# New places for the side work of a state-space stage, and a reordered end of that stage

## The edit

Places that stood as numbers in the code become tables, one for the repeated blocks (`PE_AT`, `DVE_AT`, `ACT_AT`, `POOL_AT`, `SP_AT`) and one for the last block (`PE_LAST` and so on), and many of the numbers in them are new. On ScalarE and GpSimd side work can now stand between the parts of a step. The order in which the states are summed has a list of its own. Of the last block's products, (10, 0), (14, 0) and the second half of 15 go to VectorE, where before both halves of 14 and 15 did. At the end of the stage the four groups are turned and projected out back to back, one weight split less stands ahead of the last routing, and the other splits wait until one of the last indirect stores has landed. Cut to the core:

```diff
-        SUM_AT = [7 + k + max(0, 10 - k // 7) for k in range(4 * STATE)]
-        OUT_AT = (((6, 1), (6, 1), (6, 3), (6, 3), (7, 2), (7, 3), (7, 3), (8, 0)),
-                  ((9, 3), (10, 0), (10, 1), (10, 2), (10, 3), (11, 0), (11, 0), (11, 0)))
-        GATE_AT = ((5, 0), (5, 1), (5, 2), (5, 2), (6, 0), (8, 3), (9, 1), (9, 3))
-        LAST_PRODUCTS = 2
-        TAP_AT = (((12, 0), (12, 1), (12, 3)), ((13, 3), (14, 2), (14, 3)), ((15, 0), (15, 1), (16, 2)),
-                  ((16, 3), (17, 0), (17, 1)))
-        PIECE_STEPS = (1, 3, 4, 6, 7, 9, 10, 12)
+PIECE_STEPS = (0, 3, 4, 6, 7, 9, 10, 12)
+PE_AT = {'turn0': (0, 1),
...
+         'out0': ((6, 0), (6, 1), (6, 3), (8, 0), (8, 0), (8, 0), (8, 1), (8, 2)),
+         'out1': ((9, 3), (10, 0), (10, 0), (10, 1), (10, 3), (10, 3), (11, 0), (11, 0)),
...
+         'gate': ((5, 0), (5, 1), (5, 2), (5, 3), (6, 0), (7, 2), (8, 3), (9, 0)),
...
+          'taps': (((11, 3), (11, 3), (12, 2)), ((13, 3), (14, 3), (15, 0)), ((15, 1), (15, 3), (15, 3)),
+                   ((17, 0), (17, 1), (17, 2)))}
...
+DVE_PRODUCTS = {(14, 0): (15, 3), (15, 1): (16, 0), (10, 0): (10, 3)}
+SUM_FINE = (18, 18, 19, 19, 21, 21, 21, 22, 22, 23, 25, 26, 27, 28, 28, 29, 30, 31, 33, 34, 35, 35, 36, 37, 41, 42, 43, 43, 44,
+            44, 45, 46, 46, 48, 48, 48, 48, 50, 52, 53, 54, 55, 55, 56, 57, 58, 58, 59, 61, 62, 62, 64, 64, 67, 67, 69, 69, 69,
+            69, 70, 71, 71, 71, 71)
...
                     turn_group(0)
                     turn_group(1)
-                    ranks()
+                    turn_group(2)
+                    turn_group(3)
                     out_group(0)
-                    turn_group(2)
+                    if PE_LAST["ranks_again"] >= (STATE, 0):
+                        ranks()
                     out_group(1)
-                    turn_group(3)
                     out_group(2)
+                    out_group(3)
                     turn_rows(0)
-                    out_group(3)
...
                     own_low(0)
-                    own_low(1)
                     router_pick(r)
...
-            dve.wait_ge(rows_asked, 1)
-            for m in range(2, 2 * W_LOADS):
+            dve.wait_ge(late_sent, 16)
+            for m in range(1, 2 * W_LOADS):
                 own_low(m)
...
-                    .then_inc(rows_sent[b % 2], 16)
+                    .then_inc(late_sent if (b, m) == LATE else rows_sent[b % 2], 16)
```

More of the change, by code:

```diff
@@ new lines @@
+DVE_AT = {'low_size': (4, 1),
+          'inputs': ((10, 1), (11, 2)),
+          'residual': ((8, 2), (11, 0)),
+          'variance': (11, 1),
+          'add_sizes': ((9, 0), (9, 1), (10, 1), (11, 0)),
+          'pick': (5, 0),
+          'rank': (8, 2),
+          'sum': (9, 0),
+          'invert': (11, 0),
+          'place': (12, 2),
+          'taps': (((11, 3), (11, 3), (12, 2)), ((13, 3), (14, 3), (15, 0)), ((15, 1), (15, 3), (15, 3)),
+                   ((17, 0), (17, 1), (17, 2)))}
@@ new lines @@
+ACT_AT = {'yt_copy': (3, 0),
+          'ssm_out': (3, 0),
+          'turned': ((1, 1), (3, 0)),
+          'z_part': ((4, 1), (5, 0), (6, 3), (7, 1)),
+          'size_exp': (7, 5),
+          'size_log': (7, 5),
+          'xp': ((12, 1), (13, 0), (14, 5), (17, 1)),
+          'ut_out': ((13, 4), (13, 5), (14, 0), (14, 0)),
+          'btok': (5, 1),
+          'silu': (1, 5),
+          'exp': (8, 3),
+          'normed': (13, 5)}
+POOL_AT = {'halo_fix': (0, 3),
+           'spread': (11, 3),
+           'den': (8, 2),
+           'weigh': (10, 3),
+           'member': (4, 2),
+           'sent': (3, 0),
+           'halo_sums': (4, 0),
+           'rstds': (11, 1),
+           'first_sends': ((12, 1), (14, 0), (14, 2), (15, 1)),
+           'last_sends': ((0, 0), (1, 3), (1, 3), (1, 3))}
@@ new lines @@
+SP_AT = {'x_tok': 6, 'store': 13, 'x_t': 7}
+PE_LAST = {'turn0': (0, 0),
+           'turn1': (4, 1),
+           'logits': (4, 3),
+           'ranks': (8, 2),
+           'turn_y': ((2, 2), (2, 2), (2, 3), (4, 0)),
+           'out0': ((6, 1), (6, 1), (6, 3), (6, 3), (7, 3), (8, 0), (8, 0), (8, 1)),
+           'out1': ((9, 3), (9, 3), (10, 1), (10, 1), (10, 3), (10, 3), (11, 0), (11, 0)),
+           'gate': ((5, 0), (7, 2), (8, 2), (9, 0), (9, 0), (11, 3), (12, 1), (12, 3)),
+           'skip': ((5, 0), (6, 2), (9, 2), (11, 2)),
+           'turn_again': ((14, 0), (14, 1)),
+           'logits_again': ((14, 3), (15, 0), (15, 2), (15, 3)),
+           'ranks_again': (16, 0)}
@@ new lines @@
+DVE_LAST = {'residual': ((8, 2), (11, 0)),
+            'variance': (11, 1),
+            'pick': (5, 0),
+            'rank': (8, 2),
+            'sum': (8, 3),
+            'invert': (11, 1),
+            'place': (13, 2),
+            'pick_again': (16, 0),
+            'sum_again': (16, 0),
+            'invert_again': (16, 0),
+            'rank_again': (16, 0),
+            'place_again': (16, 0)}
+ACT_LAST = {'yt_copy': (2, 5),
+            'turned': ((1, 1), (3, 1)),
+            'silu': (2, 1),
+            'exp': (7, 2),
+            'normed': (13, 5),
+            'turned_again': ((14, 0), (15, 4)),
+            'exp_again': (16, 0)}
@@ L124, in bank_counts, with fill @@
 def bank_counts():
-    fills, count = [0] * BANKS, {}
-    for i in range(-2, BLOCKS + 2):
[L128 to L134, removed]
+    place = {u: PE_AT[u] for u in ("turn0", "turn1", "logits", "ranks", "z", "btok")}
+    place.update(out0=PE_AT["out0"][0], out1=PE_AT["out1"][0], ssm=PE_AT["ssm"][0], z2=PE_AT["z"])
+    place.update({f"zc{c}": PE_AT["zc"][c] for c in range(EC)})
+    place.update({f"ut{j}": PE_AT["ut"][j] for j in range(TT)})
+    place.update({f"in{c}": PE_AT["in"][c][0] for c in range(EC)})
+    last = {u: PE_LAST[u] for u in ("turn0", "turn1", "logits", "ranks")}
+    last.update(out0=PE_LAST["out0"][0], out1=PE_LAST["out1"][0])
+    again = {"turn0": PE_LAST["turn_again"][0], "turn1": PE_LAST["turn_again"][1],
+             "logits": PE_LAST["logits_again"][0], "ranks": PE_LAST["ranks_again"]}
+    fills, count = [0] * BANKS, {}
+    def fill(u, b):
+        if b == BLOCKS - 1 and u in BY_GROUP:
+            return
+        if 0 <= b < BLOCKS and u not in (NOT_FIRST if b == 0 else ONLY_FIRST):
+            fills[bank_of(u, b)] += 1
+            count[u, b] = fills[bank_of(u, b)]
+    for i in range(-2, BLOCKS + 2):
+        if i == BLOCKS - 1:
+            both = [(last[u], u, i + BLOCK_OF[u]) for u in last] + [(again[u], u, i - 1) for u in again]
+            for _, u, b in sorted(both, key=lambda x: x[0]):
+                fill(u, b)
+        elif i != BLOCKS:
+            for u in (sorted(BANK_OF, key=place.get) if i >= 0 else BANK_OF):
+                fill(u, i + BLOCK_OF[u])
     return count
@@ L347, in wait_freed, with on_dve, products, wait_product @@
             eng.wait_ge(m_freed[bank_of(use, b)], count[use, b])
+        def on_dve(g, half):
+            b, n = divmod(g, STATE)
+            return b == BLOCKS - 1 and (n, half) in DVE_PRODUCTS
+        def products(g, half):
+            n = g - STATE * (BLOCKS - 1)
+            dve = sum(done <= (n, half) for done in DVE_PRODUCTS)
+            return 2 * g + half + 1 - dve, dve
+        def wait_product(eng, g, half):
+            if on_dve(g, half):
+                eng.wait_ge(dve_hc_done, products(g, half)[1])
+            else:
+                eng.wait_ge(hc_done, products(g, half)[0])
+        def wait_products(eng, g):
+            eng.wait_ge(hc_done, products(g, 1)[0])
+            if products(g, 1)[1]:
+                eng.wait_ge(dve_hc_done, products(g, 1)[1])
         def rows_of(b):
@@ L434, in step @@
                         hand_on(piece)
-                    if n == 5 and back:
+                    if n == SP_AT["x_tok"] and back:
                         if place:
@@ L439, in step @@
                         sp.dma_start(x_tok, d.x_tok[r]).then_inc(xtok_loaded, 16)
-                    if n == 5 and front:
+                    if n == SP_AT["store"] and front:
                         sp.wait_ge(ssm_copied, f + 1)
@@ L448, in step @@
                                      zeros.unsqueeze(1).broadcast_to([P, TOKENS // P + 1, DIM])).then_inc(zeros_stored, 16)
-                    if n == 9 and early and scans:
+                    if n == SP_AT["x_t"] and early and scans:
                         sp.wait_ge(gates_done, i + 1)
@@ L764, in between @@
                     if early:
-                        for c, whens in enumerate(IN_AT):
+                        for c, whens in enumerate(A["in"]):
                             for k, when in enumerate(whens):
-                                if at == when and (i != -1 or c < 2):
+                                if at == when:
                                     in_projection(c, k)
+                if i == -2:
+                    for c in range(EC):
+                        for k in range(KC):
+                            in_projection(c, k)
+                    return
+                if i == -1:
```

(163 more changed lines are left out.)

281 lines of the change are left out of this document (165 added, 116 removed).

## What the kernel has to compute

```python
x_and_res = x @ W_in.T                       # 256 -> 2 * 512
xc = silu(causal_conv(xp, 4 taps) + conv_b)
B, C, dt = split(xc @ W_x.T)                 # 16 + 16 + 1
dt = softplus(dt @ W_dt.T + b_dt)
h = exp(A * dt) * h + dt * B * xc            # 16 states, token by token
y = sum(h * C) + D * xc
x = layernorm(x + silu(y + res) @ W_out.T)
probs = softmax(x @ router_w.T)              # the best 2 of 8 experts, weights sum to 1
h = gelu(x @ w1[e].T + b1[e]); out = h @ w2[e].T + b2[e]
x = layernorm(x + weighted sum of the two)
```

## The kernel as it stood

| what | us |
| --- | --- |
| median of three runs | 1411.87 |
| the runs | 1411.87, 1410.05, 1413.8 |
| span of the profiled execution | 1409.7 |
| PE (matrix engine) busy | 1280.7 (91%) |
| DVE (VectorE) busy | 1100.1 (78%) |
| POOL (GpSimd) busy | 1052.2 (75%) |
| ACT (ScalarE) busy | 993.1 (70%) |

### Its profile

How to read it: one execution, slowest core, us unless ns; L and a number is a source line. 1 busy time by engine, 2 the same in 40 slices (tenths; PEclk the granted TensorE clock), 3 DMA queues, 4 the chain that set the end, 5 groups by cost and what they waited for, 6 DMA issues and landing times. The chain is left out here.

```text
span 1409.7 us, 28838 instructions
## 1 busy us (share of the span) xinstructions
PE 1280.7 (91%) x8807; PEld 1088.7 (77%) x8808; DVE 1100.1 (78%) x1836; ACT 993.1 (70%) x1364; POOL 1052.2 (75%) x920
## 2 busy tenths in 40 slices
PE   6799899999999999999997995699999999999990
PEld 2477687788787787887886884599999999999980
DVE  6879989889899899899898896666656655665664
ACT  6899998998999999999988864243343334333434
POOL 3589798798999989999989997455555555555544
PEclk8799999999999999999999997799999999999995
DMA  8523132132232332332322338325555723422226
GB/s 281 177 80 98 49 121 79 57 121 76 79 123 82 103 101 70 109 105 76 107 76 80 120 99 275 108 43 117 124 150 149 209 38 85 131 41 37 34 24 242
DMA packets 91017, 150.75 MB, mean 107 GB/s; under 512 B 10892, under 2 KB 43276, under 8 KB 90928
## 3 DMA queue, kind: packets, MB, share of 16 engines
q1 hardware_dynamic: 73216, 121.24, 26.9%
q0 software_dynamic: 16704, 27.29, 9.7%
q10 hardware_dynamic: 1008, 1.07, 0.3%
HBM read 100.79 MB, written 48.78 MB: 106 GB/s over the span
## 5 line engine op out<-in xcount | busy, mean ns | idle before, releaser
L1451 POOL TENSOR_TENSOR arena<-arena 128x1024 f32<-128x1024 f32 x252 | 599.0, 2391 | 10.3 <-DVE arena L1109 4.2
L494 PE MATMUL d_ps<-ident,arena 128*128 128x128 f32 x2048 | 318.6, 279 | 35.0 <-DVE arena L1109 28.6
L494 PEld LDWEIGHTS d_ps<-ident,arena 128*128 128x128 f32 x2048 | 242.3, 143 | 134.6 <-issue 59.9
L1109 DVE TENSOR_TENSOR_SCAN arena<-arena,carry,d_ps 128x512 f32<-128x512 f32 x256 | 314.6, 1265 | 26.8 <-PE d_ps L494 19.7
L795 ACT ACTIVATE arena<-u_tok,b_tok 128x512 f32<-128x512 f32 x508 | 324.4, 711 | 5.7 <-PE d_ps L494 4.5
L1109 DVE TENSOR_TENSOR_SCAN arena<-arena,d_ps 128x512 f32<-128x512 f32 x256 | 301.2, 1207 | 30.9 <-PE d_ps L494 20.5
L507 PE MATMUL y_ps<-ident,arena 128*128 128x128 f32 x2048 | 297.3, 274 | 7.3 <-POOL arena L1451 5.8
L1808 ACT ACTIVATE h_t<-ht_ps 128x512 f32<-128x512 f32 x142 | 84.5, 595 | 281.7 <-PE ht_ps L1863 281.6
L809 ACT ACTIVATE arena<-dt,neg_a 128x2048 f32<-128x2048 f32 x127 | 253.1, 1993 | 1.4 <-DVE arena L1109 1.4
L507 PEld LDWEIGHTS y_ps<-ident,arena 128*128 128x128 f32 x2048 | 237.4, 142 | 11.6 <-POOL arena L1451 7.6
L1848 PE MATMUL h_ps<-arena,xg_t 128*128 x852 | 217.2, 404 | 1.3 <-DVE xg_t L1940 1.3
(11 more groups left out here) (231 smaller groups left out, 1546.1 us busy)
## 6 DMA issues: line engine op xcount, KB each, us to landing
arena<-c_rows SPq DMA_DIRECT2D x128, 256.0 KB, 3.3
arena<-weight_parts SPq DMA_DIRECT2D x20, 1024.0 KB, 5.6
weight_parts<-arena SPq DMA_DIRECT2D x64, 256.0 KB, 3.6
xg<-expert_rows POOLq DMA_DIRECT2D x71, 130.0 KB, 2.4
arena<-in_pieces SPq DMA_DIRECT2D x16, 512.0 KB, 9.2
arena<-in_pieces SPq DMA_DIRECT2D x64, 128.0 KB, 3.4
expert_out<-arena SPq DMA_DIRECT2D x1, 4224.0 KB, 15.4
weight_parts<-arena SPq DMA_DIRECT2D x4, 1024.0 KB, 4.6
```

The lines of the kernel that those rows point to most:

```text
L494: last = nc.tensor.matmul(d_ps[:, c % 2, j * P:(j + 1) * P], ub[:, g % U_RING, j, c * P:(c + 1) * P], t.ident[:], start=True, stop=True, i ...
L1109: nc.vector.tensor_tensor_scan(h[:, g % H_RING, c, :], decay[:, g % D_RING, c, :], d_ps[:, c % 2, :], 0.0 if i % 2 == 0 else carry[:, n, c ...
L1451: nc.gpsimd.tensor_tensor(h[:, g % H_RING, lo:hi, :], h[:, g % H_RING, lo:hi, :], c_row[:, g % C_RING:g % C_RING + 1, :].broadcast_to([P, ...
```

## Expected

No single engine was taken as full in the repeated blocks, all four nearly so; GpSimd limits the end. 4 us in the blocks and 6 us at the end, 10 us off 1411.9, gave 1402 us, range 1392 to 1410 us.

## Measured

Run time stayed within half a per cent, down by 0.4%.

The changed kernel takes 1405.61 us (median of five executions; 1404.91 to 1406.6) against 1411.87 us before. The ratio is 0.996 with a 95% interval of 0.9948 to 0.9972: faster by 4 to 7 us.

The account below looks back on a forecast made before the run.

Parts of the forecast that it names:

- the term of the repeated blocks: Repeated blocks: a fifth of the matrix engine's idle comes back, 0.6 us a block, some 4 us over seven blocks.
- the terms of the end: End of the stage: 3.3 us for the last norm and up to 3 us from the stores, 6 us together.
- The final sums: After the last scan: VectorE runs two products, about 2.4 us, instead of four, 4.6 us; sums ready some 2 us earlier.
- The last norm: End of the stage: earlier sums and output groups ahead of turned rows bring it 3.3 us earlier, with GpSimd limiting the gain.
- The weight splits that wait: Last indirect stores: VectorE's splits wait for the sixth store; three stores no longer take 1.96 instead of 0.96 us, up to 3 us.
- The other side: Repeated blocks: moved work makes scans or weight pieces wait, each of seven blocks grows by 1.5 us, ending near 1416 us.

## Afterwards

### Why the prediction was right in the total, and where its terms were off

The main cause of the gain is the new places in the repeated blocks: these alone make the kernel 3.7 us faster (ratio 0.9974, interval 0.9964 to 0.9985; median 1409.37 us against 1412.17), and with these alone taken out the whole gain of the change is gone (ratio 1.0009), though a fall of the clock in that kernel's last block may have taken part of it. The changed kernel takes 1405.61 us; 1402 us was predicted, with a range of 1392 to 1410 us. The prediction took 10 us off, and about 6 came: the term of the repeated blocks held, and the terms of the end did not.

**The repeated blocks: some 4 us were predicted, and 3.7 us measured.** The reason given was that moving side work wins back idle of the matrix engine, about 0.6 us a block. The kind of gain is right: in block 4, where the clock stays full, 1.5 us come back (100.55 to 99.09 us), 1.1 us of them idle of the matrix engine (3.7 to 2.5 us), while VectorE does the same 92 us of work and waits less between scans. That the sum agrees is partly luck. The 0.6 us was a guess at a share of the idle, and the blocks run from 2.8 us gained to 2.6 us lost, for two reasons that were not foreseen. One is a VectorE product that takes 3.1 us instead of 1.2 to 1.7 us where it starts while a GpSimd product runs. The old places had this in block 1, the new ones have it in blocks 0 and 3, and it is worth 1.5 to 2.0 us a block. That the one holds up the other is read from their times; no run moved it alone. The other is the granted clock, which falls to half inside block 3, in the profile of the full change inside block 6 as well. In block 6 the fall can be priced: 96.3 us with it in the full change, 94.6 us without it in the kernel with the repeated places alone, 1.7 us.

**The final sums: about 2 us earlier was predicted, 0.2 us came.** The prediction counted the products that leave VectorE behind the last scan. Two products are left there instead of four, and they end at 841.5 us, 2.96 us after the last scan instead of 4.6. But the sums of step 14 wait for the first of them, and all sums that stand behind it on the matrix engine then take 3.7 us in a row (840.42 to 844.13). From the last scan to the finished sums it is 5.6 us, before 5.8. The wait for the products became matrix work that stands behind them. This is the step of the sum that failed. A second part of it is that the two products that GpSimd takes over were put at no price there, which the last norm shows.

**The last norm: 3.3 us earlier was predicted (with the 2 us above), and next to nothing came.** Projecting all four groups out ahead of the turned rows did bring the last group forward, from 12.2 to 8.9 us after the sums. The norm still comes 16.4 us after the sums, as before. The new order is worth about what was predicted of it, 1.3 us: with only the end of the stage put back, the norm comes 17.6 us after the sums, 1.2 us later. But the new last block loses as much. GpSimd now runs five products in a row until 839.2 us, 0.7 us past the last scan, where before it was done 2.0 us ahead of it (839.46 against 841.41). Its stores and its routing follow later. With the end put back, its first variance step comes 11.7 us after the sums; in the kernel before it was 10.6 us. That the two products do this is read from GpSimd's queue; no run moved them alone. GpSimd takes the variance steps one after another, with an indirect store between the first and the second, and VectorE's third and fourth residuals stand in its queue behind norms that wait for GpSimd: VectorE waits 4.3 us for `rstd` there. The prediction named GpSimd as the limit, and did not count that the change loads it further.

**The weight splits that wait: up to 3 us were predicted, and the mechanism is right.** With this wait alone the kernel is 1.6 us faster (ratio 0.9989, interval 0.9979 to 0.9998), all the last stores take 0.96 us, and the first gather comes 3.0 us earlier after the sums. With the full change it comes only 0.9 us earlier after the sums. One store is slow again (1.97 us beside the splits). And on GpSimd not only the first store of block 6 moved: each of the first seven stands one place later, and the seventh now between the spread of the router's weights and the placing of the rows, so the first store of the last block comes 28.1 us after the sums instead of 27.2. So of the 6 us that were predicted behind the last scan, 1.1 us are there at the first gather and 0.1 us at the first expert result, by the traces before and after. The new order of the end for itself gives about 1 us: with only the end put back the first expert result comes 1.1 us later after the last scan, and the kernel takes 1408.0 us, some 1.3 us more, where the two intervals overlap.

**The other side did not come about, but it lies close.** The fear was that moved work makes scans wait, at 1.5 us a block. With ScalarE's new places alone the blocks grow by up to 8 us (1440.75 us in all), and with all new places but ScalarE's most grow by 2 to 5 us (1431.2 us). In a block that grows by 8.4 us, 3.3 us are in the step with a wait of 4.1 us, and 4.2 us in the two steps behind it, where the clock had fallen to half. The places work as a set. An exponential on ScalarE and the sum that reads it on VectorE must move together, or the sum holds up the scans behind it.

What stays open: the new last block and end gain nothing when the repeated places are those of before, although they are the same code as in the full change. In the one profile of that kernel the last block is 4.9 us longer, with the clock at half in it from 772.2 to 779.1 us. That profile is of the second slowest of 12 executions, and in how many of them the clock falls there is not known. Nor is it known which single moves in the repeated blocks bring the gain.

### What to carry to other kernels

When four engines are each busy for over nine tenths, as in the blocks here, the place of a piece of side work has to be judged together with the places of what feeds it and reads it; try such places as a set, and look for a reader that was left at its old place in an in-order queue. Before counting on work taken off one engine at the end of a stage, look at what the next engine still has queued behind the same wait: here 2 us of products became matrix work that could not start earlier. A transfer that an engine prepares itself is worth keeping free of heavy neighbours when everything waits for it; by the traces, one wait in the right place brought the next stage's first transfer 3.0 us forward, the reordering of the whole end 2.1 us. And work that moves to another engine has a price there, too, when that engine's queue leads on to the end of the stage.

### What the runs showed of the hardware

The granted clock of the matrix engine fell to half (from 2.4 to 1.2 GHz) for 3.4 us in the middle of dense work: the matrix engine had been busy 101.55 of the 104.4 us before, and all of the last 11.4. It fell at nearly the same place in the three kernels with all new places in the repeated blocks, at 371.0, 371.4 and 373.7 us. The kernel before and the two others with its repeated places did not have it there. Two of the three kernels that had it had a second one in block 6, at 674.8 and 675.2 us, and 1.7 us of that block hang on it. So the order of the side work goes with whether such a fall comes; what brings it about is not shown.

The falls at the start of the last block are of another kind. The kernel before and the two others with its repeated places had them at 748.3, 751.2 and 751.8 us, and there the matrix engine had mostly waited: in the kernel before it was busy 0.75 us between 744.9 and 748.3 us. So it had with ScalarE's new places alone: in block 4 it was busy 1.28 us between 512.7 and 516.1 us, where the clock fell.

A VectorE product of 128x1024 that takes 1.2 us by itself took 3.14 us when it started 0.33 us into a GpSimd product of 2.38 us, and ended 1.1 us behind it. The other way round, GpSimd products that started while it ran took 3.4 us.

At the start of the experts the clock came back to full at 897.1 us in the changed kernel, 7.8 us after the first expert matmul (889.29), and at 898.5 us before, 5.0 us after it (893.49). So the first expert result stands only 3.0 us earlier (904.83 against 907.78), although its first matmul started 4.2 us earlier.

An indirect store on GpSimd took 0.96 us by itself and up to 1.97 us beside VectorE's weight splits of 1.2 us each. The Trainium skill, page "SBUF — State Buffer", section "SBUF: two separate sides", describes a DMA issued by GpSimd that is held up, while VectorE runs an operation in a two-port mode, because the two engines share ports. The run in which only the splits were moved agrees as to the effect: all of the last stores were back at 0.96 us. That the splits are such operations, and that it is these ports, no run here shows.
